# A vision-transformer tower: attention products on 32-partition tiles, query and key products split by tokens

**Profiler page.** The page is one execution under the profiler, slowest core; times in us unless marked ns, Lnnn a source line. Parts: engine busy times, 40 slices in busy tenths (PEclk is TensorE's granted clock), DMA queues, the critical chain, the costliest instruction groups (busy, mean ns, idle before and its releaser), DMA issues.

```text
span 89.0 us, 1461 instructions
## 1 busy us (share of the span) xinstructions
PE 78.4 (88%) x516; PEld 60.9 (68%) x516; DVE 52.1 (59%) x144; ACT 44.2 (50%) x89; POOL 17.5 (20%) x22
## 2 busy tenths in 40 slices
PE   4999698979979799979899979699999999699970
PEld 3778367548748489856886958377676888378850
DVE  4947662338786728537814248972365888694710
ACT  0854769768647673574346464739644272400000
POOL 7811492002349910000000000000523000000000
PEclk9999999999999999999999999999999999999999
DMA  1999900160270000001100002000000000010001
GB/s 21 327 388 419 401 7 0 44 135 1 61 118 7 0 0 4 7 4 30 30 0 0 7 0 45 15 0 0 0 0 0 7 0 0 0 60 0 0 0 60
DMA packets 4330, 4.89 MB, mean 55 GB/s; under 512 B 1634, under 2 KB 3426, under 8 KB 4196
## 3 DMA queue, kind: packets, MB, share of 16 engines
q1 hardware_dynamic: 3892, 4.19, 15.4%
q10 hardware_dynamic: 432, 0.62, 2.3%
HBM read 3.48 MB, written 0.27 MB: 42 GB/s over the span
## 4 chain that ended last, share of the span: by engine, by line
PE 53%; DVE 17%; ACT 10%; DMA 8%; SPq 4%; issue 4%; ACTq 0%; DVEq 0%
PE PS L1153 14%; DMA qkv_c<-qkv_f 8%; PE PS L909 5%; PE PS L1026 5%; SPq L348 4%; PE PS L1107 4%; PE PS L1005 3%; ACT lnv L461 3%; ACT rstd L464 2%; DVE mx L691 2%; DVE prob L696 2%; PE PS L954 2%; PE PS L1141 2%; PE PS L927 2%; PE PS L963 2%
## 5 line engine op out<-in xcount | busy, mean ns | idle before, releaser
L1153 PE MATMUL PS<-hsc,weo_s 128*128 128x260 f32 x56 | 14.0, 382 | 0.0
L832 DVE TENSOR_TENSOR hsc<-hid,PS 128x520 f32<-128x520 f32 x14 | 9.4, 692 | 4.5 <-PE PS L1141 4.5
L1153 PEld LDWEIGHTS PS<-hsc,weo_s 128*128 128x128 f32 x56 | 9.9, 190 | 2.0
L909 PE MATMUL PS<-zeros 128*128 128x256 f32 (+1 forms) x30 | 9.8, 457 | 1.2 <-DVE zeros L601 1.2
L1026 PEld LDWEIGHTS PS<-v,probT 65*65 65x65 f32 x128 | 8.5, 139 | 3.0 <-ACT probT L522 2.6
L1026 PE MATMUL PS<-v,probT 65*65 65x17 f32 x128 | 8.7, 210 | 1.0 <-ACT probT L522 1.0
L691 DVE TENSOR_REDUCE mx<-PS 65x8 f32<-65x520 f32 x8 | 5.6, 696 | 6.4 <-PE PS L1005 6.4
L402 POOL TENSOR_TENSOR hsp<-hid,cb_s 128x520 f32<-128x520 f32 x2 | 2.6, 1284 | 33.5 <-ACT cb_s L565 33.5
L1005 PE MATMUL PS<-k_l,q_l 128*65 128x260 f32 x32 | 8.4, 383 | 0.0
L909 PEld LDWEIGHTS PS<-zeros 128*128 128x128 f32 x30 | 6.8, 237 | 2.3 <-DVE zeros L601 1.2
L1107 PE MATMUL PS<-flat,win_s 128*128 128x260 f32 x32 | 7.9, 385 | 0.0
(11 more groups left out here) (147 smaller groups left out, 136.8 us busy)
## 6 DMA issues: line engine op xcount, KB each, us to landing
weo_s<-weo SPq DMA_DIRECT2D x1, 1024.0 KB, 7.3
qkv_c<-qkv_f SPq DMA_DIRECT2D x8, 97.5 KB, 3.5
wtok_s<-wtok SPq DMA_DIRECT2D x2, 256.0 KB, 3.7
win_s<-win SPq DMA_DIRECT2D x1, 512.0 KB, 5.4
ctx_f<-ctx_c SPq DMA_DIRECT2D x8, 32.5 KB, 2.1
out<-o_s SPq DMA_DIRECT2D x2, 130.0 KB, 1.8
x_s<-patches ACTq DMA_DIRECT2D x1, 256.0 KB, 3.1
x_s<-patches SPq DMA_DIRECT2D x1, 256.0 KB, 4.7
```

What stands on the lines that cost most here:

```text
L832: nc.vector.tensor_tensor(hsc[:, n % 3], hid[:, h, NK:PAIRS], bank(cb_bank(e), HT).unsqueeze(1).to_broadcast([EMB, NK, HT]), ALU.mult).the ...
L909: mm(bank(b, n), zeros[:, 0:EMB], zeros[:, 0:n], start=True, stop=True)
L1153: last = mm(bank(y_bank(h), HT), weo_s[:, e, k], src[:, k], start=False, stop=(e == EXPERTS - 1 and k == NK - 1))
```

**Starting point.**

| | us |
|---|---|
| median of 3 runs | 91.61 |
| lowest and highest | 90.80, 95.92 |
| the profiled execution: time, span | 90.78, 89.0 |
| busy: PE, DVE, ACT, POOL | 78.4, 52.1, 44.2, 17.5 |
| granted TensorE clock | full in every slice of the span |
| chain that ended last: PE, DVE, ACT, DMA, DMA issue (SPq) | 53%, 17%, 10%, 8%, 4% |

**Reference program.**

```python
def _L0_attn_ref(x, Wq, bq, Wk, bk, Wv, bv, Wo, bo, gamma, beta):
    B, L, D = x.shape
    H, dh = (NUM_HEAD, D // NUM_HEAD)
    Q = x @ Wq.T + bq
    K = x @ Wk.T + bk
    V = x @ Wv.T + bv
    Q = Q.reshape(B * H, L, dh)
    K = K.reshape(B * H, L, dh)
    V = V.reshape(B * H, L, dh)
    attn = jax.nn.softmax(jnp.einsum('bqd,bkd->bqk', Q, K) * dh ** (-0.5), axis=-1)
    context = jnp.einsum('bqk,bkd->bqd', attn, V).reshape(B, L, D)
    out = context @ Wo.T + bo + x
    mu = jnp.mean(out, axis=-1, keepdims=True)
    var = jnp.mean(jnp.square(out - mu), axis=-1, keepdims=True)
    return (out - mu) / jnp.sqrt(var + LN_EPS) * gamma + beta

h = concatenate([cls_tok, token_network(x)])
h = h + _L0_attn_ref(_layernorm(h), ...)
h = h + _L0_ffn_ref(_layernorm(h), ...)      # shared expert + 8 experts, top 2 of a group
```

**Change tried.** In the first half, queries, keys and values are computed straight into the regrouped place: a 16-column slice of the weights, padded to 32, is multiplied with one image's tokens and written to that image's 32 partitions. Query and key products come in two parts, tokens 0 to 32 and 33 to 64, each with its own VectorE addition that moves it into row order. The second half still goes through full products, and its four DMAs remain. Scores, contexts, denominators and the output projection become products on 32 rows or 32 columns, for one head of one image each: no block-diagonal keys, no transposing back of the contexts, no DMAs for them. The denominators are products with ones, their reciprocals Ln and Exp on ScalarE. All filler products ("keep_warm") but the first five go. Units are now two images times four heads. GpSimd centers the output weights and copies the second half's rows; the second half's Mish comes ahead of the change of activation table; the order on TensorE, VectorE and ScalarE changes. The diff, cut to its core:

```diff
-            for h in range(HALVES):
-                sp.wait_ge(s_qk, 2 * (h + 1))
-                sp.wait_ge(s_v, h + 1)
-                sp.wait_ge(s_zero, h + 1)
-                for i in range(HI):
-                    sp.dma_start(qkv_c[32 * i:32 * i + DH, h].rearrange("d j c t -> d j (c t)"),
-                                 qkv_f[:, h, i].rearrange("p c t -> p (c t)")).then_inc(s_qkvc[h][i], 16)
-            for h in range(HALVES):
-                sp.wait_ge(s_ctxc, 2 * (h + 1))
-                for i in range(HI):
-                    sp.dma_start(ctx_f[:, h, i, :], ctx_c[32 * i:32 * i + DH, h]).then_inc(s_ctxf[h], 16)
+            sp.wait_ge(s_qkv, 3)
+            sp.wait_ge(s_zero, 1)
+            for i in range(HI):
+                sp.dma_start(qkv_c[32 * i:32 * i + DH].rearrange("d j c t -> d j (c t)"),
+                             qkv_f[:, i].rearrange("p c t -> p (c t)")).then_inc(s_qkvc[i], 16)
...
+            def value_tiles(half):
+                act.wait_ge(s_tile_mm[2], half + 1)
+                nc.scalar.copy(v_l[:, 0, :, half * HI:(half + 1) * HI].rearrange("p t j -> p j t"),
+                               tiles(2, half)[:, 0]).then_inc(s_lv, 1)
...
+            def unit_copy(n):
+                act.wait_ge(s_pT, n + 1)
+                if n >= 4:
+                    act.wait_ge(s_pv, n // UI - 1)
+                nc.scalar.copy(probT[:, n % 4].rearrange("p (i g) k -> p i g k", i=UI), probTs).then_inc(s_pTs, 1)
...
+            def denominators(m):
+                act.wait_ge(s_pv, m + 1)
+                if m >= 2:
+                    act.wait_ge(s_ctxn, m - 1)
+                nc.scalar.activation(lden[:, m % 2], denominator(m), ACT.Ln).then_inc(s_lden, 1)
+                act.wait_ge(s_lden, m + 1)
+                nc.scalar.activation(rden[:, m % 2], lden[:, m % 2], ACT.Exp, scale=-1.0).then_inc(s_rden, 1)
...
+            def tile_rows(c, tokens):
+                t, done = ((q_l, s_lq), (k_l, s_lk))[c]
+                n = tokens.stop - tokens.start
+                dve.wait_ge(s_tile_mm[c], 1 if tokens.start == 0 else 2)
+                nc.vector.tensor_tensor(
+                    t[:, 0, tokens].rearrange("p t (b j) -> p b j t", b=2), tiles(c, 0, 2)[:, :, :, tokens],
+                    cols_s[:, C_TILE + CHUNKS * c:C_TILE + CHUNKS * (c + 1)].rearrange("p (b j) -> p b j", b=2)
+                    .unsqueeze(3).to_broadcast([EMB, 2, HI, n]), ALU.add).then_inc(done, 1)
...
             residual_tokens(1)
+            tile_rows(0, slice(0, SPLIT))
+            tile_rows(1, slice(0, SPLIT))
+            tile_rows(0, slice(SPLIT, TOKENS))
+            tile_rows(1, slice(SPLIT, TOKENS))
             norm_rows(1)
...
+            def context_norm(m):
+                h, part = m // 2, m % 2
...
+                dve.wait_ge(s_rden, m + 1)
+                nc.vector.tensor_tensor(ctx_c[:, h, edge_j, t_mid], context(m)[:, edge], rden[:, m % 2, edge], ALU.mult)
+                nc.vector.tensor_tensor(ctx_c[:, h, :, tokens].rearrange("p j t -> p t j"),
+                                        context(m)[:, whole].rearrange("p (t j) -> p t j", j=CHUNKS),
+                                        rden[:, m % 2, whole].rearrange("p (t j) -> p t j", j=CHUNKS),
+                                        ALU.mult).then_inc(s_ctxn, 1)
+
+            def attended_sum(h):
+                dve.wait_ge(s_cen[1], h + 1)
+                dve.wait_ge(s_w3c, 2)
+                nc.vector.scalar_tensor_tensor(out=attended_rows_of(xc[:, 1, h], h), in0=attended(h), scalar=cbo[:],
+                                               in1=attended_rows_of(n1[:, h], h), op0=ALU.add, op1=ALU.add).then_inc(s_xc[1], 1)
...
+            softmax_shift(2)
+            values(1)
+            softmax_shift(3)
+            values(0)
+            context_norm(0)
+            context_norm(1)
+
+            softmax_shift(4)
+            softmax_shift(5)
+            attended_sum(0)
+            softmax_shift(6)
+            attended_rows(0)
+            hidden_rows(0)
+            softmax_shift(7)
             flat_rows(0)
+            context_norm(2)
             router_logits(0)
             router_group(0)
+            context_norm(3)
...
+            def project_tiles(c, half, tokens=slice(0, TOKENS)):
+                pe.wait_ge(s_n1, 1)
+                pe.wait_ge(s_wtile, 2)
+                if c == 1:
+                    pe.wait_ge(s_XB, 2)
+                if c == 2:
+                    pe.wait_ge(s_lk, 2)
+                for j in range(HI):
+                    for i in range(HI):
+                        last = mm(tiles(c, half)[image_rows(i), 0, j, tokens], wtile[:, c, half * HI + j],
+                                  n1[:, 0, i * TOKENS + tokens.start:i * TOKENS + tokens.stop], start=True, stop=True)
+                if c == 2 or half == 1:
+                    last.then_inc(s_tile_mm[c], 1)
...
+            project_tiles(0, 0, first)
+            project_tiles(0, 1, first)
             token_var(1)
...
+            project_tiles(1, 0, first)
+            project_tiles(1, 1, first)
+            pe.wait_ge(s_lq, 1)
+            project_tiles(0, 0, second)
+            project_tiles(0, 1, second)
...
-                k_h = k_l[:, h].rearrange("p i t j -> p i (t j)")
-                for g in range(UG):
-                    chunk = slice((g0 + g) * TOKENS, (g0 + g + 1) * TOKENS)
-                    last = mm(scores(n)[:, g], q_h[:, chunk], k_h[:, :, chunk], start=True, stop=True)
+                k_h = k_l[:, h].rearrange("p t j -> p (t j)")
+                for g in range(PART):
+                    chunk = slice((part * PART + g) * TOKENS, (part * PART + g + 1) * TOKENS)
+                    for i in range(UI):
+                        rows = slice(32 * (i0 + i), 32 * (i0 + i) + 32)
+                        last = mm(scores(n)[:, i, g], q_h[rows, chunk], k_h[rows, chunk], start=True, stop=True)
                 last.then_inc(s_score, 1)
...
-            def unit_context(n):
-                h, g0 = unit_place(n)
-                pe.wait_ge(s_pTs, n + 1)
...
-                    pe.wait_ge(s_ctxn, n)
-                for g in range(UNIT):
-                    last = mm(pv[:, g, 0:DH + 1], probT[:, n % 2, g], v1[:, h, g0 + g // HI, g % HI],
-                              start=True, stop=True)
+            def contexts(m):
+                h, part = m // 2, m % 2
+                pe.wait_ge(s_pTs, UI * (m + 1))
+                pe.wait_ge(s_ones, 2)
+                if part == 0:
+                    pe.wait_ge(s_v1[h], 2)
+                if m == 1:
+                    pe.wait_ge(s_sub, UNITS)
+                for g in range(PART):
+                    cols = slice(g * TOKENS, (g + 1) * TOKENS)
+                    for i in range(HI):
+                        mm(context(m, image_rows(i))[:, cols], v1[:, h, part * PART + g, i],
+                           probT[:, (UI * m + i // UI) % 4, i % UI * PART + g], start=True, stop=True)
+                    for i in range(HI):
+                        last = mm(denominator(m, image_rows(i))[:, cols], ones[:],
+                                  probT[:, (UI * m + i // UI) % 4, i % UI * PART + g], start=True, stop=True)
                 last.then_inc(s_pv, 1)
 
...
+            unit_scores(0)
+            project_tiles(1, 0, second)
+            project_tiles(1, 1, second)
+            project_tiles(2, 0)
+            unit_scores(1)
+            project(1)
+            project(0)
+            project_tiles(2, 1)
+            unit_scores(2)
+            project(2)
+            unit_transposes(0)
+            values(0, 1)
+            unit_scores(3)
+            unit_transposes(1)
+            values(0, 0)
+            unit_transposes(2)
+            contexts(0)
+            unit_transposes(3)
+            contexts(1)
+            unit_scores(4)
+            unit_scores(5)
+
+            def attend_out(h):
+                pe.wait_ge(s_cwo, 1)
+                pe.wait_ge(s_ctxn, 2 * (h + 1))
                 if h == 1:
...
+                    pe.wait_ge(s_sub, ALL_UNITS)
+                for j in range(CHUNKS):
+                    for i in range(HI):
+                        last = mm(attended(h)[:, i], cwo[image_rows(i), j], ctx_c[image_rows(i), h, j], start=(j == 0),
+                                  stop=(j == CHUNKS - 1))
+                last.then_inc(s_cen[1], 1)
...
+            attend_out(0)
+            unit_scores(6)
+            unit_transposes(4)
+            norm_var(1, 0)
+            unit_transposes(5)
+            center_residual(0)
+            unit_scores(7)
+            center_attended(0)
+            unit_transposes(6)
+            values(1, 0)
             norm_var(2, 0)
-            context_images(1, 0)
-            context_images(1, 1)
-            keep_warm(WARM_TAIL, 1)
+            values(1, 1)
+            unit_transposes(7)
+            contexts(2)
+            contexts(3)
...
+            pe.wait_ge(s_sub, ALL_UNITS)
             pair(0, 0)
```

(240 more changed lines are left out.)

288 lines of the change are left out of this document (97 added, 191 removed).

**Estimate beforehand.** DMA waits bound the kernel until regrouping, then TensorE and VectorE alternate; experts keep TensorE nearly full. Softmax from near 22 us, norm work ending near 42, router at 48.5 instead of 52.5, tail neutral: 87.2 us, range 83.5 to 92.

**Effect.** The edit cost 8.0% of the run time.

The kernel after is slower: 98.65 us as the median of four runs (97.84 to 102.59) against 91.26 us before, a ratio of 1.080 with a 95% interval of 1.066 to 1.094. The granted TensorE clock, 1.00 in the profile of before, averaged 0.876, 0.876, 0.860 and 0.814 in its four runs, of 98.24, 97.84, 99.06 and 102.59 us. The ratio leaves out the slowest run of each kernel (102.59 and 95.92 us).

A forecast was written before the change was run, and what follows sets the result against it.

The forecast's parts named there:

- some 4 us faster: Whole kernel: router's first product at about 48.5 us instead of 52.5, 4 us gained; forecast time 87.2 us.
- the sum: First half up to the router: first product, four evictions, waits, eight softmax units, drain, norm work and context stages, to 48.5 us.
- dropped fillers give it back: Tail: removing filler products was to offset the about 1 us cost of the larger output product.
- The strongest rival named: Small products run serially at 59 ns, 3.8 us per 64-record stage; time about 95 us; slower overall given 0.21.
- the estimate of half of 59: Products on 32 rows or columns: half the present 57 to 59 ns per record, since four tiles lie side by side.
- The evictions: Ahead of the second half's normalised rows: four VectorE reads of PSUM, about 1,050 columns and 1.4 us each.
- the 22 forecast: Softmax start near 22 us, about 1 us earlier than before, after first product, four evictions and some waits.
- forecast for 48.5 us: Router's first product: start at about 48.5 us instead of 52.5, 4 us gained.
- the dropped DMA wait: First half: the 3.58 us DMA wait behind the normalised rows goes away.
- not near 42: End near 42 us for eight 1.39 us VectorE units, values, a 5 us drain and the first half's norm work.
- not 6.5: From near 42 us to the router at about 48.5: exponential, transposes, copy and two context stages.
- the larger output product: Tail: output product of 64 records costs about 1 us, given back by dropped fillers.

**Why the prediction was wrong.**

It forecast 87.2 us, some 4 us faster (4 us from the median of 91.61 us then on record would be 87.6); the kernel took 98.65 us against 91.26 before.

**The main cause is TensorE's clock, which the sum took as full.** This is the step that failed: the prediction counted the dropped filler products (products whose result nothing reads) only as time given back ("dropped fillers give it back"). In the new kernel the clock fell to 1.2 GHz from 23.2 to 26.6, from 36.8 to 53.9 and from 60.7 to 64.1 us, 24 us of 96.4, which cost some 9 us by the estimate below. Before the first two falls TensorE had done little. The lines give a stretch, its length and first TensorE's busy time (records in brackets); the granted clock stands third from the end. In the kernel after:

```profile
14.00:23.00 9.00, 6.09 (x315) 4.69 (x314) 4.88 (x9) 1.74 (x6) 5.51 (x11) 1.00 0.02 4
33.50:36.50 3.00, 1.42 (x64) 1.09 (x64) 0.68 (x2) 0.79 (x3) 2.02 (x3) 1.00 0.00 0
```

and in the kernel before, whose clock did not fall in this run:

```profile
14.00:23.00 9.00, 8.19 (x36) 5.85 (x36) 4.52 (x9) 7.40 (x14) 1.35 (x1) 1.00 0.22 44
```

Inside the dips it was busy nearly all the time and at half speed. Putting 16 filler products into the new kernel's waits, with two waits ahead of them and nothing else, held the clock at 0.997 or more in four of four runs and gave 91.24 us: 7.4 us back, all that it had lost against the kernel before. The cost also shows without an edit between runs: the new kernel with only four of these fillers took 89.09, 90.25, 95.84 and 103.79 us at mean clocks of 1.00, 0.981, 0.909 and 0.796. That is 72 us for 1.0 of mean clock, by which the new kernel itself, at 0.876, would take about 89.3 us instead of 98.24 at full clock (an estimate). Taking the fillers out of the kernel before cost nothing that can be measured (91.64 us, clock 0.96 to 0.98), so it is the lost fillers and the new waits together. The kernel before is not safe from it either: beside the experiments it ran 15 times, ten times at a clock of 0.996 or more, in 90.75 to 92.34 us, and five times at 0.881 to 0.981, in 93.28 to 101.91 us. How much activity keeps the clock up was not settled: the new kernel with four fillers kept it in one run with TensorE busy 6.62 of the 9.00 us from 14 to 23 us, and before the third fall TensorE was busy 3.40 of the 4.70 us from 56 us on, against 3.68 in the kernel before.

The Trainium skill (TensorE: Matmul & The Clock Gate, "Part 1: The HAM clock gate (the "warmup" mystery)") says that 1.2 GHz is the idle state, which activity lifts, and that one kernel runs a different number of products at it from run to run. The trace agrees on the two levels, and the four runs from 89.09 to 103.79 us on the variation.

**The strongest rival named, small products one after another at 59 ns, did not happen.** 64 records of 33 columns took 0.77 us (12 ns each), a context stage of 64 records 1.1 us (17 ns), where the rival had 3.8; the estimate of half of 59 was still too high for these, the products on 32 columns. Of the products on 32 rows, the output product's 64 records took 2.05 us, 32 ns each, as estimated, and a score unit's 16 records 0.62 us, 39 ns each, somewhat more. The Trainium skill (the same page, "Part 3: Packing small matmuls — row/col tiling") says that products on different 32-row or 32-column tiles run concurrently; the trace agrees with these prices, all of them below the 57 to 59 ns of the kernel before.

**The evictions were mis-sized.** They were put at some 1,050 columns and 1.4 us each; the four images lie on different partitions, so each has 264 or 256 columns and took 0.62 to 0.64 us. Softmax nevertheless began at 21.36 us, near the 22 forecast, because VectorE waited 3.3 us for products between them instead (0.47, 0.70, 1.46 and 0.67 us). That this term came out is luck.

**The split has a cost of its own that was not foreseen.** It doubles the query and key records from 128 to 256, and within them and the value products behind them TensorE stood still for 1.26 and 0.64 us with nothing in the profile to wait for (a third such gap, 0.70 us, lies in a context stage and is no cost of the split). Giving each product all 65 tokens again, with no other change, took 93.41 us, at a clock of 0.870 to 0.906; at full clock it shortens the stretch from the normalised rows to the fourth unit's subtraction from 13.8 to 11.8 us.

**Up to the router the sum came out at full clock, in part by luck.** The router's first product was forecast for 48.5 us; with four fillers put back, in the run at full clock, it came at 48.35, 4.2 us earlier than before, so the gain from the dropped DMA wait and the shorter products is there. But within the sum two misses cancel: the last softmax subtraction ended at 44.2 us, not near 42, and from there to the router it took 4.2 us, not 6.5. With the clock as it was in the new kernel, the router's first product came at 55.77.

**The tail was not neutral.** The prediction put the larger output product at 1 us, given back by the dropped fillers. In the same run at full clock the stretch from the router's first product to its transposes takes 55.75 - 48.35 = 7.4 us; before it was 4.8, from 52.52 to the transposes at 57.28:

```profile
57.28 0.31 PE PS L1126 x4
```

The second half's output product (2.05 us) now lies between the router's steps, and its sum sits in VectorE's order ahead of the ranking, which waits 1.36 us for it. So 1.7 us of span is left at full clock (87.3 against 89.0), not 4.

**What to carry to other kernels.**

Look at what a change does to TensorE's waits before pricing its products: where products get much cheaper and fillers go with them, check the granted clock first, and put independent products back into the waits if it dips. Here 16 of them held the clock in four of four runs, and four did so in one of four. A time at full clock and one at 0.88 of it cannot be compared as they stand; put the clock beside each time. Very small products also have a price per record (64 took 1.11 us at 65 columns and 0.77 us at 33), so cutting them further to start the next stage sooner can start it later.

**What the runs showed of the hardware that was not expected.**

TensorE stood still for 0.35 to 1.26 us at fixed places in its instruction stream, at matmul records 218, 344 and 594 (the profiled run with four fillers shows one more, at 720), in steps of 125 or 126 records or twice that, about 252 instructions with the weight loads, whatever was computed there. The kernel before, with 516 records in its span against 1,136, shows no such gap on TensorE. The instruction queue moved 9 packets and 0.15 MB in the kernel after and 4 packets, 0.07 MB, in the kernel before. That the engine waits there for its next block of instructions is inferred from these numbers; no run isolates it.

The Trainium skill (Runtime: NRT & Kernel Launch, "Instruction fetch mechanics") says that instructions come in blocks of 256 and that the fetch is mostly hidden. The spacing of 250 to 252 comes near that; hidden it was not here, with records 12 to 17 ns apart.
